# Attention sums in groups of eight key steps, twelve sigmoid buffers, half the scratch for dynamic transfers

## The edit

The sums of two groups of four key steps of one pair of heads are now taken together, eight steps in a row, at the visit where the second of them was taken; a pair of heads with an odd number of groups takes its last one alone. The ring of sigmoid outputs grows from 6 to 12 buffers of 2 KB in each partition, and the scratch for dynamic transfers is set to 8192 bytes. The places of all other items in the order stay as they are, since sums have no cost in it.

```diff
-ATS = 6
+ATS = 12
+GROUP = 2
...
-    out = []
-
-    def sums(j):
-        for h in range(first + 4 * j, first + 4 * j + 4):
-            out.append((0.0, ("av", b, h)))
-        if (4 * j + 4) % n == 0:
-            out.append((0.0, ("oe", b, (4 * j) // n)))
+    out, due = [], {}
+    for c in range(8):
+        for j in range(0, b + 1, GROUP):
+            group = range(c * (b + 1) + j, c * (b + 1) + min(j + GROUP, b + 1))
+            due[2 * group[-1] + 3] = group
+
+    def sums(group):
+        for j in group:
+            for h in range(first + 4 * j, first + 4 * j + 4):
+                out.append((0.0, ("av", b, h)))
+        if (group[-1] + 1) % (b + 1) == 0:
+            out.append((0.0, ("oe", b, group[-1] // (b + 1))))
 
     for r in range(4 * n):
         c, p = divmod(2 * r, n)
-        if r % 2 and r > 2:
-            sums((r - 3) // 2)
+        if r in due:
+            sums(due[r])
...
-    sums(2 * n - 1)
+    sums(due[4 * n + 1])
...
-        nc = bass.Bass("TRN2", target_bir_lowering=False)
+        nc = bass.Bass("TRN2", target_bir_lowering=False, dynamic_dma_scratch_size=8192)
```

## The program it belongs to

```python
x = x + _L0_attn_ref(_layernorm(x), ...)      # x: (8, 4096, 1024)
x = x + _L0_ffn_ref(_layernorm(x), ...)       # silu(gate) * up, 1024 -> 3072 -> 1024
x = x + _L1_attn_ref(_layernorm(x), ...)      # banded linear attention, span 256
x = x + _L1_ffn_ref(_layernorm(x), ...)       # quantized input, ternary weights

def _L0_attn_ref(x, bv_q, bv_k, bv_v):
    x_h = x.reshape(B, T, H, HD)
    Q = x_h * jnp.sign(bv_q)
    K = x_h * jnp.sign(bv_k)
    V = x_h * jnp.sign(bv_v)
    scores = jnp.einsum('bqhd,bkhd->bhqk', Q, K) * SCALE
    attn = jnp.where(causal, jax.nn.sigmoid(scores * 4.0), 0.0)
    out = jnp.einsum('bhqk,bkhd->bqhd', attn, V)
```

## The kernel as it stood

| | |
|---|---|
| time, median of three | 2696.14 us (2695.42 to 2713.93) |
| time of the profiled execution | 2693.05 us |
| its span on the slowest core (core 7) | 2691.4 us |
| spans of the 8 cores | 2671.2 to 2691.4 us |
| granted TensorE clock, mean, of the 8 cores | 0.949 to 0.955 of full speed |
| TensorE busy | 2292.0 us (85%) |
| ScalarE busy | 1233.6 us (46%) |
| VectorE busy | 1226.8 us (46%) |
| GpSimd busy | 307.9 us (11%) |
| TensorE's share of the chain that ended last | 70% |

### Its profile

One profiled execution on the slowest core, in us unless ns is written; L12 is line 12 of the kernel. 1 busy time (PEld: TensorE's weight loads), 2 busy tenths in 40 slices (PEclk: granted clock), 3 DMA queues, 4 the chain that ended last, 5 costly groups with the idle time before them and its releaser, 6 DMA issues.

```text
span 2691.4 us, 46147 instructions; the slowest of 8 cores (2671.2 to 2691.4 us)
## 1 busy us (share of the span) xinstructions
PE 2292.0 (85%) x13184; PEld 956.6 (36%) x13184; DVE 1226.8 (46%) x2306; ACT 1233.6 (46%) x1500; POOL 307.9 (11%) x314
## 2 busy tenths in 40 slices
PE   1689668898989988999999999999898998887973
PEld 0343223333434333333333343333333333333441
DVE  2445236635465436625464335632335412266345
ACT  1342113333444445555565675666666666720010
POOL 1001021202011101102010010100101000011011
PEclk9889889999999999999999999999999999899986
DMA  8639977588457942367335762356633355222720
GB/s 154 175 74 171 198 195 157 138 196 258 103 141 198 281 140 91 117 221 231 99 117 170 232 172 94 110 165 218 172 99 113 122 166 186 76 86 97 259 84 32
DMA packets 181981, 410.93 MB, mean 153 GB/s; under 512 B 56688, under 2 KB 64880, under 8 KB 181616
## 3 DMA queue, kind: packets, MB, share of 16 engines
q1 hardware_dynamic: 169648, 363.93, 43.4%
q0 software_dynamic: 12096, 44.05, 10.8%
HBM read 393.24 MB, written 58.72 MB: 168 GB/s over the span
## 4 chain that ended last, share of the span: by engine, by line
PE 70%; DVE 12%; issue 7%; DMA 5%; ACT 3%; another core or an unknown queue 2%; DVEq 1%; POOL 0%; ACTq 0%; SPq 0%; POOLq 0%
PE F L711 20%; PE F L735 11%; PE S L672 9%; PE F L720 8%; PE O L688 8%; PE F L780 5%; ACT at L612 3%; DMA wb<-w 2%; PE F L695 2%; PE F L795 2%; DVE st L896 1%; PE F L701 1%; DVE st L897 1%; PE F L804 1%
## 5 line engine op out<-in xcount | busy, mean ns | idle before, releaser
L612 ACT ACTIVATE at<-S 128x1024 bf16<-128x1024 f32 (+3 forms) x1152 | 1031.6, 952 | 864.7 <-PE S L672 863.8
L711 PE MATMUL F<-fq,w 128*128 128x512 bf16 x3072 | 727.3, 386 | 22.5 <-DVE sg L1109 6.6
L711 PEld LDWEIGHTS F<-fq,w 128*128 128x128 bf16 x3072 | 286.6, 99 | 419.3 <-issue 119.8
L735 PE MATMUL F<-w,h 128*128 128x512 bf16 x1536 | 369.7, 388 | 45.1 <-DMA w<-wb 19.3
L672 PE MATMUL S<-qh,kv 64*128 64x512 bf16 (+1 forms) x2240 | 344.5, 375 | 62.0 <-ACT at L612 49.9
L566 POOL TENSOR_TENSOR rs<-ve,half 128x1 f32<-128x1 f32 x160 | 105.8, 661 | 1825.5 <-DVE ve L901 1805.8
L688 PE MATMUL O<-at,kv 128*64 128x512 bf16 (+1 forms) x2240 | 286.1, 378 | 0.0
L1109 DVE SCALAR_TENSOR_TENSOR sg<-F,sg 128x512 f32<-128x512 f32 x192 | 132.3, 689 | 304.1 <-ACT sg L639 303.7
L639 ACT ACTIVATE sg<-F 128x512 f32<-128x512 f32 x192 | 114.7, 598 | 282.6 <-PE F L711 269.1
L735 PEld LDWEIGHTS F<-w,h 128*128 128x128 bf16 x1536 | 140.7, 99 | 248.8 <-issue 109.4
L1115 DVE TENSOR_TENSOR h<-sg,F 128x512 bf16<-128x512 f32 x192 | 131.6, 686 | 139.2 <-PE F L711 134.5
(11 more groups left out here) (109 smaller groups left out, 1656.0 us busy)
## 6 DMA issues: line engine op xcount, KB each, us to landing
w<-wb SPq DMA_DIRECT2D x372, 512.0 KB, 4.3
kv<-kvd SPq DMA_DIRECT2D x280, 256.0 KB, 3.6
w<-wgu POOLq DMA_DIRECT2D x60, 512.0 KB, 7.7
wb<-w SPq DMA_DIRECT2D x40, 512.0 KB, 8.1
x<-XIN SPq DMA_DIRECT2D x32, 512.0 KB, 8.7
w<-ad SPq DMA_DIRECT2D x32, 512.0 KB, 4.9
XOUT<-x SPq DMA_DIRECT2D x32, 512.0 KB, 5.5
kvd<-fq SPq DMA_DIRECT2D x7, 1024.0 KB, 5.4
```

The costliest lines, as they stand in the source:

```text
L612: a.activation(out=G.at[g % ATS][:, :, 0:n], in_=G.S[g % 2][:, :, 0:n], func=AF.Sigmoid, scale=0.5).then_inc(G.sa, 1)
L711: mm = t.matmul(G.F[u.bank][:], weights(load)[:, w0 + dc * 128:w0 + dc * 128 + 128], G.fq[:, dc, :], start=dc == 0, stop=dc == 7)
L735: mm = t.matmul(G.F[u.bank][:], G.h[:, h0:h0 + 128], weights(load)[:, j * 512:j * 512 + 512], start=n % 6 == 0 and j == 0, stop=n % 6 == 5 ...
```

## Forecast, written ahead of the run

TensorE was taken to set the pace from about 400 to 2300 us; about 16 us saved in O runs, less 3 us for ScalarE and some for blocks 0 to 2, gave 2684 us, range 2670 to 2703 us.

## Measured

The kernel now needs 0.63% more time.

The changed kernel takes 2713.07 us, the median of 21 runs, against 2696.26 us before (21 runs). The ratio is 1.0063 with a 95% interval of 1.0044 to 1.0081: it is slower by 0.6%. In some executions the cores of one die, or of both, show a lower granted clock and take some per cent longer; the ratios, the median cores and the times of the experiments leave these out. In the profiled execution, cores 2 and 3 had a granted clock of 0.86 to 0.90 between 400 and 800 us, where the others had 0.93 to 0.96.

The account below looks back on a forecast made before the run.

Parts of the forecast that it names:

- a merged run saves 0.13 us, 128 times: TensorE's O runs: sixteen matmuls take 1.83 us where two runs of eight took 1.96; 128 runs go, about 16 us saved.
- only 3 us of it would be lost to ScalarE: Visits losing their O run: ScalarE has 0.98 us less for two sigmoids; score waits lengthen, then shorten at the doubled run.
- the clock was put at nothing: TensorE's granted clock: the prediction has no term for it.
- The way to the slower side that the prediction named: At some 40 of 86 score waits the removed 0.98 us O run is paid in full: 39 us against 16, about 2719 us.
- The row that it cited: TensorE timeline row before the change, cited for score waits that had a 0.98 us O run ahead of them.
- The two other steps: The turning's 114.8 us wait for O's eviction stays; smaller scratch may delay some weight transfers early, counted as nothing.

Follow-up runs that it names:

- the last pair: Sigmoids of 128 columns, twelve buffers and halved scratch in both kernels, sums of four against sums of eight: 2638.13 to 2641.47 us against 2638.52 to 2641.58 us.
- both shortened pairs: Kernels without and with the grouping: sigmoids halved, 2646.17 and 2659.07 us; sigmoids of 128 columns, ratios 0.977 and 0.9771 to the kernel before.

## Review

### Why the prediction was wrong

Forecast were 2684 us and a gain of 12 us; measured were 2713.07 us and a loss of 17 us (ratio 1.0063, 1.0044 to 1.0081). The grouping of the sums is the cause: with it undone, and the twelve buffers and the halved scratch left in, the median of the eight cores came back to 2688.7 us, against 2687.5 us for the kernel before on the same chip and 2700.8 us for the change on another (kernel before there 2686.7). What the merged runs saved was eaten by longer waits of the scores for ScalarE (51.8 to 65.9 us), which the prediction had put at 3 us, and the clock granted to TensorE fell, which it had put at nothing.

**That a merged run saves 0.13 us, 128 times, was right.** Sixteen matmuls of the sums (tile O) take 1.85 us to the next start where two runs of eight took 1.96 to 1.98 us: 0.11 to 0.13 us each, so 14 to 17 us of TensorE's work went.

**That only 3 us of it would be lost to ScalarE was the step that failed.** The prediction said that a visit (two steps of scores) without its O run gives ScalarE less time, and that the doubled run gives it back. The waits of the scores for ScalarE rose by 14 us (51.8 to 65.9) and all waits of TensorE from 393.4 to 409.4 us, which takes back the whole saving. Most of it arises at 12 of the 128 places that lost a run: those where no dense run (tile F) stands between the two visits. At one of them a 1.05 us O run was replaced by a wait of 1.06 us for a sigmoid, and from the scores to the dense run behind the wait it took 2.95 us both before and after. On core 5, with the two traces matched run by run, the waits at these 12 places rose from 1.6 to 12.1 us. The doubled run does not give it back: it mostly stands behind a dense run, where nothing waits, and for the place named it took 0.86 us more. The other 116 places, with a dense run ahead, gave their time free nearly in full.

**Waits with the engine idle were taken to be the only price, and the clock was put at nothing.** Two more terms belong to the 14 us that the median core lost. The busy time of the scores rose by 3.7 us (344.5 to 348.2): a run of four score matmuls that a wait cuts in two takes twice 0.39 us, where a whole run takes 0.60 us, and waits stand between two score matmuls more often (94 times on core 5, where it was 76). And the granted clock of the median core fell from 0.9505 to 0.9475 over the span, up to 9 us of full clock; between 1600 and 2000 us it was 0.97 on seven cores, where the cores had 0.98 to 0.99. Saving 15, waits 16 and cut score runs 4 come to a loss of 5 us, against 14 measured; the clock can hold the other 9, but that is a loose bound: with the grouping undone the clock missed some 5 us against the kernel before on its chip, and the median core was only 1 us later. The terms are read from different cores and runs and may overlap, so how the 14 us divide stays rough. That the clock falls because the waits are longer shows at one place near 1930 us. Several waits for sigmoids close together come to 2.4 us there in the kernel before and to 4.0 us in the change (core 5). The clock fell there on one core of eight in the kernel before, on two of eight with the grouping undone and on all eight in the change, and on core 5 the eight dense matmuls behind the waits took 3.57 us in place of 1.89. For the whole span it is argued, not shown.

That the loss hangs on ScalarE's speed is shown by shortening the sigmoids: grouped against ungrouped, the median core lost 14 us with sigmoids of 952 ns, 9 us with 565 ns (some 3 us at least of it a longer filling of more buffers) and 2 us with 381 to 383 ns. In the last pair all else is equal (2641.2 and 2639.5 us for the slowest core), and in both shortened pairs the median core's granted clock is the same with and without the grouping (0.954 and 0.954, 0.9555 and 0.9555). So the clock's fall goes with the waits for long sigmoids. Even with the shortest sigmoids the saving did not show, since the waits for ScalarE and VectorE behind the scores rose from 29.0 to 38.6 us, 5.8 us of it at the same 12 places. Why the rest rose was not followed further.

**The way to the slower side that the prediction named was the right mechanism, at the wrong size.** It priced the loss at 2719 us, if at some 40 waits the O run taken out were paid in full and the doubled run gave nothing back, 39 us in all. There are 12 such places and their waits rose by 10.5 us, which by itself would have left the change 4 to 6 us faster. That 2719 us lies nearer to the measured time than the forecast is luck: the cut score runs and the clock, which this way did not count, belong to the rest. It was set aside for the guess that the doubled run does give back, and the range ended at 2703 us. The row that it cited has no wait in it: the scores start right behind the O run. At a wait it has to be seen what stands between the two score runs, and whether the run that is to be moved is all that stands there.

**The two other steps held.** The wait of O's turning by TensorE for its eviction stayed (114.8 and 113.9 us), and the smaller scratch delayed nothing that can be seen: the weights that GpSimd's transfers bring land in 7.6 us (7.7 before).

### What to carry to other kernels

A run of matmuls between a result and the next use of its buffer is worth more than its length in TensorE time: it is also the time in which the other engine works. Before such runs are merged to save a switch (0.12 us here), look at each place that loses one and ask which engine it was covering; a doubled run elsewhere covers nothing more. Here the waits rose by 1.6 us at 116 of the 128 places that lost a run, and by 10.5 us at the other 12, most of what all merges saved; merging only at the 116 was not tried. With only two score buffers ahead of the sigmoid these 12 visits waited 0.52 to 1.34 us each, although twelve buffers stood behind it.

### What the runs showed of the hardware

Some cores of a die can have a lower granted clock for a while without the whole die: in the profiled execution of the change cores 2 and 3 had 0.87 and 0.86 between 400 and 600 us and their neighbours 0 and 1 had 0.94. The Trainium skill ("TensorE: Matmul & The Clock Gate", Part 1) describes a limit that takes a whole die at once; here the measurement differs, as two of four cores show the low clock and two do not (0.81 on cores 2 and 3 between 510 and 550 us, 1.00 on cores 0 and 1). With the grouping undone it is cores 6 and 7 that had 0.81 between 200 and 300 us, and cores 4 and 5 had 0.95 and 0.97. The loss does not hang on such cores: the slowest core is 11 us behind the median core in the change (2711.9 and 2700.8 us) and 12 us in the kernel before on the same chip (2698.85 and 2686.7 us).
